# A third array of sums for the last two experts of a mixture-of-experts block

### What is the reference?

```python
x = x + ga * attention(layernorm(x) * (1 + ca) + sa)
h = layernorm(x) * (1 + cb) + sb
topv, topi = lax.top_k(softmax(h @ router_w + router_b), 2)   # then topv / topv.sum()
pv, pp = lax.top_k(prio, 768)            # per expert, over 8192 (token, choice) pairs
tok, w = pp // 2, pv                     # 0 where a slot is not valid
out_e = (gelu(h[tok] @ w1 + b1) @ w2 + b2) * w
out = zeros((4096, 128)).at[tok].add(out_e)
x = x + gb * (layernorm(out) * ln_g + ln_b)
```

### Which lines change?

A third array of sums is cleared at the start, behind the second (four more DMAs, 2 MB). The rows of expert 6 are written to it, and those of expert 7, which may meet rows of expert 6, are added to it by the DMA (`compute_op=ALU.add`) once expert 6's scatters have landed. The first two arrays are complete after expert 5. SP then loads the first one whole into `ACC` and the first half of the second into `RB`; VectorE adds that half between the results of experts 6 and 7, and the other half, loaded into the same tile when the first is added, after expert 7. When expert 7's scatters have landed, only the third array is loaded and added.

```diff
-        second = PTf[:, 0:NB * T].rearrange("p (b n) -> p b n", b=NB)
+        late_rows = PTf[:, 0:NB * T].rearrange("p (b n) -> p b n", b=NB)
+        second = RB[:, :, :]
...
-        acc_scr = nc.dram_tensor("acc_scr", [2 * NROWS, D], F32).ap()
+        acc_scr = nc.dram_tensor("acc_scr", [3 * NROWS, D], F32).ap()
...
             clear_sums(1)
+            clear_sums(2)
...
+            def load_rows(tile, k, b, name):
+                sp.dma_start(tile.rearrange("p (a f) -> p a f", a=QT), acc_rows[k, :, b]).then_inc(s[name], 16)
+
             for k in range(2):
-                sp.wait_ge(s[f"added{k}"], 8 * SB * NE)
+                sp.wait_ge(s[f"added{k}"], 48 * SB)
+            for b in range(NB // 2):
+                load_rows(ACC[:, b], 0, b, f"rows_in{2 * b // NB}")
+                load_rows(second[:, b], 1, b, "second_in")
+            for b in range(NB // 2, NB):
+                load_rows(ACC[:, b], 0, b, f"rows_in{2 * b // NB}")
+            sp.wait_ge(s["presum"], 1)
+            for b in range(NB // 2, NB):
+                load_rows(second[:, b - NB // 2], 1, b, "second_in")
+            sp.wait_ge(s["added3"], 16 * SB)
             for b in range(NB):
                 step = [b < end for _, end in LAST].index(True)
-                for k, rows in enumerate((ACC, second)):
-                    sp.dma_start(rows[:, b].rearrange("p (a f) -> p a f", a=QT), acc_rows[k, :, b]).then_inc(s[f"acc_in{step}"], 16)
+                load_rows(late_rows[:, b], 2, b, f"acc_in{step}")
...
             def scatter(e, par):
                 wait("y_sb", 2 * e + 1)
                 wait("idx_out", e + 1)
+                name = f"added{par}"
+                if isinstance(e, int) and e > 5:
+                    name = f"added{e - 4}"
+                if name == "added3":
+                    wait("added2", 16 * SB)
                 for n in range(SB):
...
+                    if name == "added3":
+                        pool.indirect_dma_start(acc_scr, rows, yw[:, par, P * n:P * n + P], None, bounds_check=3 * NROWS - 1,
+                                                oob_is_err=True, compute_op=ALU.add).then_inc(s[name], 16)
...
+                if isinstance(e, int) and e > 5:
+                    dve.tensor_scalar(idx_add[:, par, :], idx[:, SB * e:SB * e + SB], float(2 * NROWS), None, ALU.add)\
+                       .then_inc(s["idx_out"], 1)
...
+            def add_second(k):
+                dve.wait_ge(s[f"rows_in{k}"], 64)
+                dve.wait_ge(s["second_in"], 64 * k + 64)
+                rows = ACC[:, NB // 2 * k:NB // 2 * (k + 1), :]
+                dve.tensor_tensor(rows, rows, second, ALU.add).then_inc(s["presum"], 1)
+
             expert(6, 0, ahead=False)
+            add_second(0)
             expert(7, 1, ahead=False, more=False)
-
+            add_second(1)
+            dve.wait_ge(s["presum"], 2)
 
             def last_stats(q):
                 first, end = LAST[q]
-                dve.wait_ge(s[f"acc_in{q}"], 32 * (end - first))
+                dve.wait_ge(s[f"acc_in{q}"], 16 * (end - first))
                 rows = ACC[:, first:end, :]
-                dve.tensor_tensor(rows, rows, second[:, first:end, :], ALU.add).then_inc(s["fsum"], 1)
+                dve.tensor_tensor(rows, rows, late_rows[:, first:end, :], ALU.add).then_inc(s["fsum"], 1)
...
-NSCRATCH = 11
+NSCRATCH = 15
```

More of the change, by code:

```diff
@@ L233, in adaln_moe_block @@
             sel_ps sel_steps cnt_ps search_steps off_ps scan G_steps oh_sb idx_ps slot_free idx_steps idx_sb off_sb
-            gathered0 gathered1 xT2_ps xT2_sb wsel_sb h1_ps h1_sb w_exp0 w_exp1 b_exp y_ps y_add y_sb idx_out added0 added1
-            acc_in0 acc_in1 acc_in2 acc_in3 fsum fstat faggr fsteps frstd fshift fnorm fmul fgain fadd out_done""".split()
+            gathered0 gathered1 xT2_ps xT2_sb wsel_sb h1_ps h1_sb w_exp0 w_exp1 b_exp y_ps y_add y_sb idx_out added0 added1 added2 added3
+            rows_in0 rows_in1 second_in presum acc_in0 acc_in1 acc_in2 acc_in3 fsum fstat faggr fsteps frstd fshift fnorm fmul fgain fadd out_done""".split()
         s = {n: sem(n) for n in names}
@@ L352, in _ @@
                 sp.dma_start(wo[32 * q:32 * q + HD, :, :], wo_v[q]).then_inc(s["wo_in"], 16)
-            acc_z = acc_scr.rearrange("(k n p) f -> p k n f", k=2, p=P)
+            acc_z = acc_scr.rearrange("(k n p) f -> p k n f", k=3, p=P)
             h2_z = h2_scr[BASE + NTOK:, :].rearrange("(n p) f -> p n f", p=P)
@@ L406, in _ @@
                     load_expert(2 * it + par + 2, par)
+            acc_rows = acc_scr.rearrange("(k n) f -> k n f", k=3)[:, BASE:BASE + NTOK, :].rearrange("k (b a p) f -> k p b a f", a=QT, p=P)
+            def load_rows(tile, k, b, name):
+                sp.dma_start(tile.rearrange("p (a f) -> p a f", a=QT), acc_rows[k, :, b]).then_inc(s[name], 16)
             for k in range(2):
-                sp.wait_ge(s[f"added{k}"], 8 * SB * NE)
-            acc_rows = acc_scr.rearrange("(k n) f -> k n f", k=2)[:, BASE:BASE + NTOK, :].rearrange("k (b a p) f -> k p b a f", a=QT, p=P)
+                sp.wait_ge(s[f"added{k}"], 48 * SB)
[8 more added lines that the diff above has]
+            sp.wait_ge(s["added3"], 16 * SB)
             for b in range(NB):
                 step = [b < end for _, end in LAST].index(True)
-                for k, rows in enumerate((ACC, second)):
-                    sp.dma_start(rows[:, b].rearrange("p (a f) -> p a f", a=QT), acc_rows[k, :, b]).then_inc(s[f"acc_in{step}"], 16)
+                load_rows(late_rows[:, b], 2, b, f"acc_in{step}")
             for n, b in enumerate(ADDS):
@@ L1040, in scatter @@
                     rows = bass.IndirectOffsetOnAxis(idx_add[:, par, n:n + 1].bitcast(U32), 0)
-                    pool.indirect_dma_start(acc_scr, rows, yw[:, par, P * n:P * n + P], None, bounds_check=2 * NROWS - 1,
-                                            oob_is_err=True).then_inc(s[f"added{par}"], 16)
+                    if name == "added3":
+                        pool.indirect_dma_start(acc_scr, rows, yw[:, par, P * n:P * n + P], None, bounds_check=3 * NROWS - 1,
+                                                oob_is_err=True, compute_op=ALU.add).then_inc(s[name], 16)
+                    else:
+                        pool.indirect_dma_start(acc_scr, rows, yw[:, par, P * n:P * n + P], None, bounds_check=3 * NROWS - 1,
+                                                oob_is_err=True).then_inc(s[name], 16)
             pool.wait_ge(s["scratch_zero"], 16 * NSCRATCH)
@@ L1414, in result @@
                 dve.nop(nofuse=True)
-                dve.tensor_tensor(idx_add[:, par, :], idx[:, bass.ds(SB * e, SB)], offs[:, bass.ds(SB * e, SB)], ALU.add)\
-                   .then_inc(s["idx_out"], 1)
+                if isinstance(e, int) and e > 5:
+                    dve.tensor_scalar(idx_add[:, par, :], idx[:, SB * e:SB * e + SB], float(2 * NROWS), None, ALU.add)\
+                       .then_inc(s["idx_out"], 1)
+                else:
+                    dve.tensor_tensor(idx_add[:, par, :], idx[:, bass.ds(SB * e, SB)], offs[:, bass.ds(SB * e, SB)], ALU.add)\
+                       .then_inc(s["idx_out"], 1)
                 dve.wait_ge(s["wsel_sb"], e + 1)
```

### Where does the old version spend its time?

The page is one execution under the profiler, slowest core; times in us unless marked ns, Lnnn a source line. Parts: engine busy times, 40 slices in busy tenths (PEclk is TensorE's granted clock), DMA queues, the critical chain, the costliest instruction groups (busy, mean ns, idle before and its releaser), DMA issues.

```text
span 717.7 us, 12900 instructions
## 1 busy us (share of the span) xinstructions
PE 506.2 (71%) x3745; PEld 300.4 (42%) x3745; DVE 458.7 (64%) x1225; ACT 285.9 (40%) x509; POOL 386.9 (54%) x512
## 2 busy tenths in 40 slices
PE   1748969898998989989989995320025999887300
PEld 1213535454554546555545532110012677565300
DVE  6669646877768787688775702567774655531177
ACT  1430526664575655657665663010000332232022
POOL 4380236485465663755645563178007677777444
PEclk9979989999999999999999998555555999999855
DMA  7068722514425144151340010501001222321274
GB/s 210 7 177 202 216 53 51 148 20 93 126 45 151 22 92 121 34 144 43 72 138 8 20 21 20 134 15 7 0 0 48 65 79 82 107 83 49 67 196 118
DMA packets 68590, 58.93 MB, mean 82 GB/s; under 512 B 14004, under 2 KB 61876, under 8 KB 68212
## 3 DMA queue, kind: packets, MB, share of 16 engines
q1 hardware_dynamic: 65464, 51.71, 28.4%
q0 software_dynamic: 3072, 6.49, 3.0%
HBM read 32.12 MB, written 26.06 MB: 81 GB/s over the span
## 4 chain that ended last, share of the span: by engine, by line
PE 46%; DVE 15%; issue 11%; SPq 8%; DMA 8%; POOL 7%; ACT 3%; DVEq 1%; POOLq 0%; ACTq 0%
PE S L515 9%; PE S L469 7%; PE S L490 7%; PE S L524 5%; PE S L691 4%; PE S L444 3%; PE S L471 3%; SPq L272 3%; POOL PT L1031 2%; DVE rope L1347 2%; PE S L682 2%; DMA den_scr<-Y 2%; ACT PT L746 2%; POOL acc_scr L1041 2%; SPq L359 1%
## 5 line engine op out<-in xcount | busy, mean ns | idle before, releaser
L1163 DVE TENSOR_REDUCE nmx<-S 128x1 f32<-128x512 f32 (+3 forms) x352 | 205.9, 633 | 76.1 <-PE S L471 73.8
L746 ACT ACTIVATE PT<-S 128x512 f32<-128x512 f32 x320 | 168.9, 599 | 67.7 <-PE S L490 67.3
L912 POOL TENSOR_SCALAR_AFFINE_SELECT PT<-PT 128x256 f32<-128x256 f32 x256 | 94.8, 406 | 128.4 <-ACT PT L746 128.4
L469 PE MATMUL S<-Kt,Qt 96*128 96x512 bf16 (+3 forms) x512 | 129.1, 312 | 24.9 <-DVE nmx L1163 13.8
L490 PE MATMUL S<-Qt,Kt 98*128 98x512 bf16 (+3 forms) x512 | 95.8, 306 | 14.7 <-issue 6.7
L471 PE MATMUL S<-causal,identb 128*128 128x128 bf16 x512 | 99.7, 225 | 0.0
L515 PE MATMUL S<-PT,V 128*32 128x512 f32 (+3 forms) x1056 | 81.4, 450 | 3.0 <-POOL PT L912 3.0
L1031 POOL DMA_INDIRECT PT<-h_scr,Qt x48 | 50.3, 1048 | 56.9 <-issue 50.4
L469 PEld LDWEIGHTS S<-Kt,Qt 96*128 96x128 bf16 x512 | 51.2, 100 | 69.7 <-DVE nmx L1163 29.1
L490 PEld LDWEIGHTS S<-Qt,Kt 98*128 98x128 bf16 x512 | 43.5, 101 | 51.9 <-ACT PT L746 17.2
L1041 POOL DMA_INDIRECT acc_scr<-PT,Qt x48 | 49.5, 1032 | 19.2 <-issue 13.4
(11 more groups left out here) (179 smaller groups left out, 698.5 us busy)
## 6 DMA issues: line engine op xcount, KB each, us to landing
qk_scr<-parts SPq DMA_DIRECT2D x32, 192.0 KB, 2.7
Qt<-qk_scr SPq DMA_DIRECT2D x32, 192.0 KB, 3.2
Kt<-qk_scr SPq DMA_DIRECT2D x32, 192.0 KB, 3.5
qk_scr<-parts SPq DMA_DIRECT2D x32, 128.0 KB, 2.8
acc_scr<-RB SPq DMA_DIRECT2D x8, 512.0 KB, 5.6
V<-in_w SPq DMA_DIRECT2D x16, 256.0 KB, 3.2
RB<-rden_scr SPq DMA_DIRECT2D x36, 64.0 KB
h_scr<-h SPq DMA_DIRECT2D x9, 256.0 KB, 3.4
```

Of the source, the lines that this page charges most:

```text
L469: pe.matmul(bank[:, e * w:e * w + w], Qt[0:TROWS, par, g % 2, g // 2, P * qt:P * qt + P], Kt[0:TROWS, par, g // 2, 0:w], start=True, stop= ...
L746: act.activation(o, bank if k < 2 else bank.rearrange("p (h n) -> p h n", h=2), ACT.Exp, scale=SCALE)\
L912: pool.affine_select(out=blocks, in_=blocks, compare_op=ALU.is_ge, fill=0.0, base=0, pattern=[[0, 2], [1, P]], channel_multiplier=-1).then ...
L1163: dve.tensor_reduce(nmx[:, hf, qt, o + 1 - heads:o + 1], S[:, EXP_BANKS + n % MAX_BANKS, 0:heads * w].rearrange("p (e n) -> p e n", e=head ...
```

### How fast was the old version?

| | before |
|---|---|
| median of 3 runs (lowest to highest) | 720.65 us (715.41 to 722.14) |
| profiled execution: time / span | 719.46 us / 717.7 us |
| busy share PE / DVE / ACT / POOL | 71% / 64% / 40% / 54% |
| last scatter issued | 675.91 us |
| first load of the sums issued | 678.24 us |
| first output block issued | 702.16 us |

### What was expected?

SyncE's DMA queue was taken to bound the start, TensorE the attention, with loads before the sums deciding the tail. Clears +5.2, loads -4.4, early sum +2.6 and adding scatters +1.0 gave +4.4 us: 725 us, within 719 to 731.

### Did it help?

New time over old: 1.0118, so slower.

The kernel after takes 730.02 us (median of 4 runs, 729.31 to 731.36) against 720.74 us (4 runs): ratio 1.0118, 95% interval 1.0086 to 1.0149, so 6 to 11 us slower. The profiled execution took 729.52 us, span 727.8 against 717.7 us: 10.1 us to account for.

A forecast was written before the change was run, and what follows sets the result against it.

The forecast's parts named there:

- within 1%: Whole kernel: time after the change within 1% of the time before, given chance 0.66.
- the four new clears at the start: Start, SyncE's DMA queue: clears ahead of the first denominators' transfer lengthen VectorE's and TensorE's waits by about 5.2 us.
- the attention gives nothing back: Attention behind the start: bound by TensorE, it has no gap that gives the 5.2 us delay back.
- The gain of the loads: Tail: loads after the last scatter fall from sixteen to eight, and the first sum needs one; 4.4 us gained.
- The early sum: Tail, VectorE ahead of expert 7: it ends near 669.8 us, against expert 7's result taken at 667.13; about 2.6 us lost.
- GpSimd's wait for expert 6's scatters: Tail, before expert 7's scatters: the prediction gave this wait no term in its sum.
- The adding scatters: Tail, expert 7's scatters now adding in the DMA: put at 1 us lost, with no row showing such a transfer.
- The counter-case of the prediction: Tail: six adding scatters each take twice 1.28 us, 7.7 us more, not 1.0; 732 us, slower by over 1%, chance 0.28.

### Why was the prediction right in its main path and short in its sum?

725 us was forecast, within 719 to 731, as about 4.4 us of loss; the kernel takes 730.02, 9.3 us over the 720.74 before. The likeliest case named was "within 1%"; the ratio is 1.0118 (1.0086 to 1.0149), just beyond. The time lies 1 us under the upper end of the range, with twice the loss that was added up: that the range held is in part luck, as two terms of the sum were too small.

**Main cause: the four new clears at the start.** SyncE issues them ahead of the first exchange of the softmax denominators, and VectorE and with it TensorE stand still until that exchange comes back. In the kernel before, the new clears alone, of an array that nothing uses, made it 728.65 against 721.45 us (ratio 1.0105), and TensorE's wait near 90 us grew from 6.7 to 13.1 us. In the changed kernel the clears moved into the last attention step, where they hold the queue 5.7 us but delay the next exchange by only 0.8, put that wait at 7.3 us, and the kernel took 726.65 us in place of 730.02. In the change's trace 5.8 us of the 10.1 by which it is longer are lost ahead of expert 7's second layer, 5.2 of them by the last exchange. So adding the clears cost 7.2 us by the medians and moving them away gave back about 4; in the profiles of these two kernels 2.7 and 2.9 us lie between the last exchange and expert 7, where TensorE waited longer for an expert's rows and ran at its lower clock, and no edit acts there. The share of the clears is thus known to 2 to 3 us. This step was forecast with its path, and at 5.2 us, the time that four clears had held the queue. It was mis-sized a little: eight clears took 12.52 us where four took 5.20, as the last three took 2.0 us each in place of 1.3, and the exchange came 6.4 us late. That the attention gives nothing back held nearly: in the last step the exchange was still 6.5 us late with the clears alone, and 5.2 in the change.

**The gain of the loads**, of which eight in place of sixteen stand behind the last scatter, was forecast at 4.4 us and is 4.4 in the trace: 0.8 before the first sum and 3.6 behind it.

**The early sum**, which VectorE has in its order ahead of expert 7's result, was forecast to hold that result up by 2.6 us and cost 4.5. Two numbers behind it were off. Expert 5's last scatter, started at 655.31 us in the kernel before, was taken to have landed about 658, when the loads can start. In the kernel before, VectorE's index for expert 7, which waits for it, ran only 4.1 us after that start (timeline, 655 to 662 us):

```profile
659.39 0.17 DVE L1415 TENSOR_TENSOR Qt<-Qt 128x6 int32<-128x6 int32 x1 [0.28 <-DMA acc_scr<-PT,Qt]
```

After the change the loads began 3.9 us after it. In the trace with the clears moved they began 2.3 us after it, and the early sum cost 2.9 us: this term hangs on when that landing comes. Why it came at 2.3 us once and near 4 otherwise is not shown. And the eight loads took 10.2 us (664.89 to 675.12), not 9.4: they run beside expert 6's scatters and the four loads behind them, with the DMA engines 90% busy from 664 to 676 us.

A further step was put at nothing: GpSimd's wait for expert 6's scatters, to which expert 7's are added. In the change it is hidden behind the early sum. With the sum put behind expert 7's result the kernel took 731.01 us, no less: GpSimd then waits for expert 6's scatters, which land 6.4 us after the last one's start (2.3 to 4.1 us where no such loads ran), and the sums fall on the scatters of expert 7. That it is the loads that delay them is read from the busy DMA engines (94% from 666 to 678 us in that trace); no run took the loads away alone.

**The adding scatters**, the six of expert 7, were put at 1.0 us, with no row to go by, and cost 4.2 (3.2 in their spacing, 1.0 in landing). Written plainly, with the wait for expert 6 kept, the kernel took 727.47 us, and the trace from the first of these scatters to the load behind them was 3.5 us shorter. What is left of the 4.2 is mainly a scatter that ran 2.08 us in place of 0.98 beside VectorE's second sum. The counter-case of the prediction, these six at twice their spacing, had the right mechanism at a smaller size: they stood 1.99 us apart on average, not 2.56.

So two terms of the sum failed, the early sum and the addition, short by 1.9 and 3.2 us. With the clears moved the change still took 726.65 against 721.60 us, and its tail was 2.9 us longer in the trace: the tail is a loss by itself. With the clears moved, the sum put behind and the writes plain together, the kernel took 719.72 against 721.45 us: of the 4.4 us, 1.5 to 1.9 were left.

### What carries over to other kernels?

A new buffer that must be cleared puts its clears somewhere: look at which transfer stands behind them in the queue and who waits for it, since 2 MB issued in front of a waited-for exchange delayed it by 6.4 us, more than the 4.4 that the tail could return. When work is taken out of the last stretch and put under the stretch before, price what that stretch already does with the same queue and engines: expert 6's scatters took 6.4 us to land beside the early loads, where others took 2.3 to 4.1 without them. When the sum hangs on an operation that no row shows (here a scatter that adds), let the range take its cost as open, and look for a row that shows the landing you assume.

### What did the runs show of the hardware?

An adding scatter of 128 rows is another transfer than a plain one. It kept GpSimd 1.55 us in place of 0.98, and in the profile's line of the software queue (packets, MB, share) the change shows

```profile
q0 software_dynamic: 3744, 6.49, 3.7%
```

and the same kernel with plain writes

```profile
q0 software_dynamic: 3072, 6.49, 3.1%
```

That is 672 packets more for the same bytes, 112 for each of the six adding scatters.

A scatter that started while VectorE ran its 128 x 2,048 sum of two operands in SBUF didn't end until 0.86 or 0.87 us after the sum's end (plain) or 1.43 to 1.47 us after it (adding), in six cases of five traces; one that had started before the sum was drawn out by 0.3 us at most. The Trainium skill, page "SBUF — State Buffer", section "SBUF: two separate sides", describes a port pair shared by VectorE and GpSimd as "an **exclusive lock**, not a bandwidth split", which a VectorE operation with two SBUF inputs takes against a GpSimd operation that reads SBUF. By that rule whichever starts first makes the other wait for the whole instruction. The ends of the scatters that started during a sum agree; the other half does not show here, as a sum that started during a scatter took its 2.28 or 2.29 us all the same. That the scatter's work on GpSimd is such a reading operation no run here shows by itself.

Scatters issued by GpSimd landed late beside loads issued by SyncE, though the queues are separate (6.4 us after the last one's start, against 2.3 to 4.1 without such loads). The Trainium skill, page "Trainium Kernel Development and Optimization", section "Key Constraints", says that DMAs issued from the queues of SyncE, ScalarE and GpSimd all run on the same 16 DMA engines and interleave. The trace agrees, with those engines 94% busy from 666 to 678 us.
